# Four skip additions behind the convolution, and the statistics of odd mixed tiles over three engines

**Profile.** One profiled execution on the slowest core, in us unless ns is written; L12 is line 12 of the kernel. 1 busy time (PEld: TensorE's weight loads), 2 busy tenths in 40 slices (PEclk: granted clock), 3 DMA queues, 4 the chain that ended last, 5 costly groups with the idle time before them and its releaser, 6 DMA issues.

```text
span 619.9 us, 8640 instructions; the slowest of 8 cores (609.5 to 619.9 us)
## 1 busy us (share of the span) xinstructions
PE 556.2 (90%) x3297; PEld 380.0 (61%) x3297; DVE 533.0 (86%) x793; ACT 260.9 (42%) x292; POOL 259.8 (42%) x167
## 2 busy tenths in 40 slices
PE   1676899999999999997989999998999879888998
PEld 1453687887877888885657734444454445566665
DVE  2699599999998999999797379999798899899993
ACT  2755222232222322230423211114556658898981
POOL 1378986665675666740220100027577730300300
PEclk9898799999999999999899989998999979998999
DMA  6844069879897889881300700000000100000000
GB/s 195 261 136 108 1 85 139 122 99 122 105 108 105 86 111 90 99 84 24 85 1 2 187 1 1 1 0 2 0 1 1 69 0 2 2 3 1 2 19 18
DMA packets 24098, 38.37 MB, mean 62 GB/s; under 512 B 3605, under 2 KB 8469, under 8 KB 24058
## 3 DMA queue, kind: packets, MB, share of 16 engines
q1 hardware_dynamic: 24058, 37.83, 37.4%
HBM read 37.14 MB, written 0.69 MB: 61 GB/s over the span
## 4 chain that ended last, share of the span: by engine, by line
PE 29%; DVE 18%; issue 4%; ACT 1%; POOL 0%; DVEq 0%; ACTq 0%
PE psum L921 11%; DVE sb_work L1761 6%; PE psum L1610 2%; PE psum L1575 2%; PE psum L979 2%; PE psum L1564 2%; PE psum L948 2%; DVE sb_x L1095 1%; DVE sb_choice L1150 1%; PE psum L972 1%; DVE sb_stats L1101 1%; PE psum L1003 1%; PE psum L1593 1%; DVE sb_work L1241 1%; PE psum L1662 1%
## 5 line engine op out<-in xcount | busy, mean ns | idle before, releaser
L582 POOL TENSOR_TENSOR sb_region_c<-sb_region_a,sb_region_b 128x2048 f32<-128x2048 f32 x31 | 116.2, 3749 | 53.9 <-DVE sb_kv_low L639 53.3
L622 PE MATMUL psum<-sb_kv_high,sb_windows_high 128*128 128x512 f32 x320 | 126.2, 394 | 8.5 <-PEq L293 5.4
L921 PE MATMUL psum<-sb_region_d,sb_region_b 128*128 128x512 f32 x256 | 127.1, 622 | 3.3 <-DVE sb_work L1241 3.3
L571 ACT CAST sb_kv_high<-sb_region_c 128x2048 fp32r<-128x2048 f32 x31 | 59.1, 1908 | 161.5 <-PE psum L622 150.6
L622 PE MATMUL psum<-sb_kv_high,sb_windows_low 128*128 128x512 f32 x320 | 125.6, 392 | 0.0
L622 PE MATMUL psum<-sb_kv_low,sb_windows_high 128*128 128x512 f32 x320 | 125.5, 392 | 0.0
L1761 DVE TENSOR_SCALAR_CACHE_REDUCE sb_work<-psum,sb_small 128x1024 f32<-128x1024 f32 x64 | 79.7, 1276 | 1.9 <-PE psum L1564 1.5
L639 DVE TENSOR_TENSOR sb_kv_low<-sb_region_c,sb_kv_high 128x1792 fp32r<-128x1792 f32 x31 | 74.1, 2389 | 7.2 <-ACT sb_kv_high L571 7.2
L664 DVE TENSOR_TENSOR sb_region_c<-psum,sb_turned_ctx 128x2048 f32<-128x2048 f32 x31 | 71.0, 2292 | 6.7 <-PE psum L622 4.3
L622 PEld LDWEIGHTS psum<-sb_kv_high,sb_windows_high 128*128 128x128 f32 x320 | 60.7, 190 | 24.1 <-issue 11.5
L921 PEld LDWEIGHTS psum<-sb_region_d,sb_region_b 128*128 128x128 f32 x256 | 45.7, 197 | 42.2 <-issue 38.4
(11 more groups left out here) (248 smaller groups left out, 823.8 us busy)
## 6 DMA issues: line engine op xcount, KB each, us to landing
sb_windows_high<-k_parts SPq DMA_DIRECT2D x32, 256.0 KB, 6.2
sb_windows_low<-k_parts SPq DMA_DIRECT2D x32, 256.0 KB, 8.0
sb_x<-x SPq DMA_DIRECT2D x4, 1024.0 KB, 12.2
sb_region_c<-ctx SPq DMA_DIRECT2D x16, 256.0 KB, 7.8
sb_turned_ctx<-ctx_turned SPq DMA_DIRECT2D x32, 128.0 KB, 3.1
sb_region_d<-L_xattn_Wkv SPq DMA_DIRECT2D x4, 512.0 KB, 3.9
sb_keys<-L_ffn_weight SPq DMA_DIRECT2D x1, 1024.0 KB, 7.3
sb_x<-L_ffn_expert_w SPq DMA_DIRECT2D x1, 1024.0 KB
```

The lines of the kernel that those rows point to most:

```text
L571: nc.scalar.copy(m.kv_high[:, u, :], m.kv[:, u, :]).then_inc(kv_high, 1)
L582: nc.gpsimd.tensor_tensor(four(m.kv[:, g % 2, :]), v[:, :, g, :].unsqueeze(2).to_broadcast(shape), c[:, :, g, :].unsqueeze(3).to_broadcast ...
L622: last = nc.tensor.matmul(m.psum[:, NC * u + lc, :], weights, rows[:, u, chunk], start=(mc == 0 and n == 0), stop=(mc == lc and n == len(p ...
L921: last = nc.tensor.matmul(out[:, u, :], cT[:, c, t, :], m.w_kv[:, c, column:column + D], start=(c == 0), stop=(c == NC - 1 and n < NT))
```

**Timings so far.**

- time, median of 3 (lowest, highest): 621.77 us (618.41, 622.62)
- profiled execution: time, span of the slowest core: 621.85 us, 619.9 us
- busy: TensorE, VectorE, ScalarE, GpSimd: 90%, 86%, 42%, 42%
- the block of the convolution on this core: 64.7 to 293.2 us
- VectorE's conversion of the digit bits, the last work of the first block on it: 62.06 us, 1.13 us
- one mixed tile added to x (VectorE, L1095): 0.742 us
- ScalarE's pass over 128x512 with scale and shift (L498), median: 0.82 us
- GpSimd's product of 128x1 by 128x1 (L1968): 0.19 us
- a step of ROUTE on TensorE, from one to the next: 4.33 us

**Reference program.**

```python
# x: (8, 256, 512); per batch of the first mixer: v = layernorm(x), c = ctx_2048, 8 heads
def _L0_xattn_ref(v, k, bias, x1, x2, num_heads):
    kv = vr[:, :, :, None, :] * x2r[:, :, None, :, :]
    k_f = jnp.fft.rfft(k.astype(jnp.float32), n=fft_size)
    y = jnp.fft.irfft(jnp.fft.rfft(kv, n=fft_size) * k_f[None, :, None, None, :], n=fft_size)[..., :L]
    skip = bias.astype(jnp.float32).reshape(H, num_heads)[None, :, :, None, None]
    y = y + kv * skip
    out = jnp.einsum('bhijl,bhil->bhjl', y, x1r)
    return out.reshape(B, D, L)

x = x + jnp.tanh(g_xattn[0]) * _L0_xattn_ref(_layernorm(x, axis=-1), L0_xattn_k, fside_S2_0, ctx_2048, ctx_2048, 8)
x = x + jnp.tanh(g_ffn[0]) * _L0_ffn_ref(_layernorm(x, axis=-1), ...)     # routed experts
x = x + jnp.tanh(g_xattn[1]) * _L1_xattn_ref(_layernorm(x, axis=-1), ...)  # quantised attention
x = x + jnp.tanh(g_ffn[1]) * _L1_ffn_ref(_layernorm(x, axis=-1), ...)      # ternary weights
```

**Change tried.** GpSimd's additions of the last four tiles leave the first block and stand behind GpSimd's work of the convolution. The conversion of the digit bits moves to the start of the third stage, the splitting of the key bias on GpSimd from its start into ROUTE. In MIX an even tile keeps its `bn_stats` and `bn_aggr`. For an odd tile the addition to x also sums its rows (`accum_out`), GpSimd makes the mean and its negative from the sum, ScalarE sums the squares of what is left without the mean (`Square` with a bias and `accum_out`), and VectorE divides by the row length, for all odd tiles of a group at once.

```diff
--- before.py
+++ after.py
@@ -220,6 +220,7 @@
 
     m.k_bias_given, m.k_bias_rest = keys[0:3, 1536:2048], keys[0:3, 6144:6656]
     m.k_bias_parts = [keys[0:3, at:at + 256].bitcast(BF16) for at in (6656, 6912, 7168)]
+    m.squares = keys[:, 7424:7936]
     m.raw, m.quant = (keys[:, at:at + NC * D].rearrange("p (c n) -> p c n", c=NC) for at in (2048, 4096))
     m.keysT = [t.bitcast(BF16).rearrange("p (t h k) -> p t h k", t=NT // 2, h=HEADS)[0:3 * HD] for t in (keys[:], m.region_a[:])]
 
@@ -260,6 +261,7 @@
     skip_ready = sem("skip_ready")
     skip_added = sem("skip_added")
     TILES = [*range(0, NT, NQ), *range(1, NT, NQ)]
+    m.last_tiles = TILES[-GROUP:]
 
     def tiles_of(g):
 
@@ -403,7 +405,6 @@
 
 
             dve.wait_ge(small_loaded, 16 * len(smalls))
-            nc.vector.tensor_copy(m.bits_f[:, :, 0], m.bits[:, 0:STEPS, 0]).then_inc(consts_ready, 1)
 
         @block.gpsimd
         def _(pool):
@@ -423,8 +424,9 @@
             deviations(0)
             deviations(1)
             for g in range(GROUPS):
-                for t in range(GROUP * g, GROUP * (g + 1)):
-                    skip_add(t)
+                if g + 1 < GROUPS:
+                    for t in range(GROUP * g, GROUP * (g + 1)):
+                        skip_add(t)
                 if g + 2 < GROUPS:
                     deviations(g + 2)
 
@@ -595,6 +597,10 @@
                 split_last(g)
                 if g + 2 < NG:
                     form(g + 2)
+            for n, t in enumerate(m.last_tiles):
+
+
+                nc.gpsimd.tensor_tensor(m.x[:, t, :], m.x[:, t, :], m.skip_stage[:, n, :], ALU.add)
 
         @block.tensor
         def _(pe):
@@ -725,6 +731,8 @@
     k_high = sem("k_high")
     k_rest = sem("k_rest")
     keysT_done = sem("keysT_done")
+    means_ready = sem("mixed_means_ready")
+    squares_done = sem("mixed_squares_done")
     magnitudes_ready = sem("magnitudes_ready")
     keysT_taken = sem("keysT_taken")
     last_step = sem("last_keys_step")
@@ -875,6 +883,12 @@
                 pool.wait_ge(step, 8 - n)
             nc.gpsimd.memset(ones, 1.0).then_inc(step, 1)
 
+        def mean(r):
+
+            pool.wait_ge(mix_added, r + 1)
+            nc.gpsimd.tensor_scalar(m.stats[:, r, 1:2], m.stats[:, r, 0:1], -1.0 / D, None, ALU.mult).then_inc(means_ready, 1)
+            nc.gpsimd.tensor_scalar(m.mean_var[:, r, 0:1], m.stats[:, r, 0:1], 1.0 / D, None, ALU.mult).then_inc(means_ready, 1)
+
         def split(t):
             k, parts = by_head(m.k_work[t % K_BUFFERS]), m.k_parts[:, t % 2]
 
@@ -889,12 +903,15 @@
             pool.wait_ge(k_high, 2 * t + 2)
             nc.gpsimd.tensor_tensor(parts[:, :, 2, :], k, parts[:, :, 1, :], ALU.subtract).then_inc(k_rest, 1)
 
-        split_bias(m.k_bias_given, m.k_bias_rest, m.k_bias_parts, k_bias_loaded, k_bias_step)
         for b in range(END):
+            if b in MIX:
+                mean(PER * b + 1)
             if b == MIX.stop - 2:
-                deviations(slice(0, EARLY), 2 * EARLY + 2)
+                deviations(slice(0, EARLY), EARLY + 3)
             if b == MIX.stop - 1:
-                deviations(slice(EARLY, NT), 2 * NT + 2)
+                deviations(slice(EARLY, NT), NT + 4)
+            if b == ROUTE.start + 2:
+                split_bias(m.k_bias_given, m.k_bias_rest, m.k_bias_parts, k_bias_loaded, k_bias_step)
             if b == SOFTMAX:
                 pool.wait_ge(normed, NT - NQ)
                 place_bias(m.keys_bias, m.keys_ones, m.k_bias_parts, k_bias_step)
@@ -1093,7 +1110,7 @@
 
             dve.wait_ge(mixT_back, r + 1)
             nc.vector.scalar_tensor_tensor(m.x[:, r, :], TURNED[r % TURNS], m.gates[:, 0:1], m.x[:, r, :],
-                                           ALU.mult, ALU.add).then_inc(mix_added, 1)
+                                           ALU.mult, ALU.add, accum_out=m.stats[:, r, 0:1] if r % 2 else None).then_inc(mix_added, 1)
 
         def moments(r):
 
@@ -1102,10 +1119,13 @@
 
         def aggregate(tiles, counted):
 
-            dve.wait_ge(norm_stats, tiles.stop + counted)
-            for r in tiles:
+            by_squares = slice(tiles.start + 1, tiles.stop, 2)
+            dve.wait_ge(norm_stats, tiles.stop // 2 + counted)
+            for r in tiles[::2]:
                 nc.vector.bn_aggr(m.mean_var[:, r, :], m.stats[:, r, :]).then_inc(norm_stats, 1)
-            dve.wait_ge(norm_stats, tiles.stop + counted + len(tiles))
+            dve.wait_ge(squares_done, tiles.stop // 2)
+            nc.vector.tensor_scalar(m.mean_var[:, by_squares, 1], m.stats[:, by_squares, 2], 1.0 / D, None, ALU.mult).then_inc(norm_stats, 1)
+            dve.wait_ge(norm_stats, tiles.stop // 2 + counted + len(tiles) // 2 + 1)
             nc.vector.tensor_scalar(m.var_eps[:, tiles.start:tiles.stop], m.mean_var[:, tiles.start:tiles.stop, 1],
                                     LN_EPS, None, ALU.add).then_inc(norm_stats, 1)
 
@@ -1288,6 +1308,7 @@
                 nc.vector.tensor_scalar(m.v_top[:, c * P:(c + 1) * P], m.ident[:], v_inv[:, c:c + 1], None, ALU.mult).then_inc(v_amax_step, 1)
 
         nc.vector.memset(m.v_top[:], 0.0).then_inc(v_step, 1)
+        nc.vector.tensor_copy(m.bits_f[:, :, 0], m.bits[:, 0:STEPS, 0])
         nc.vector.tensor_copy(m.cand[:, 0, :], m.bits[:, 0, :]).then_inc(cand_ready, 1)
         for b in range(END):
             if b == MIX.stop - 1:
@@ -1296,13 +1317,12 @@
             if b in MIX:
                 for r in range(PER * b, PER * (b + 1)):
                     add_mixed(r)
-                    if r:
+                    if r % 2:
                         moments(r - 1)
                 if b == MIX.stop - 3:
                     aggregate(range(0, EARLY), 1)
                 if b == MIX.stop - 1:
-                    moments(NT - 1)
-                    aggregate(range(EARLY, NT), EARLY + 1)
+                    aggregate(range(EARLY, NT), EARLY // 2 + 2)
             if b in ROUTE:
                 for i in range(PER * (b - ROUTE.start), PER * (b - ROUTE.start + 1)):
                     if i + 3 < NT:
@@ -1356,6 +1376,13 @@
                 act.wait_ge(mixT_back, r - 1)
             nc.scalar.copy(m.mix_stage[:, r % 2, :].rearrange("p (c k) -> p c k", c=NC), mixT[:, :, r, :]).then_inc(staged, 1)
 
+        def squares(r):
+
+            act.wait_ge(means_ready, r + 1)
+            if r > 1:
+                act.wait_ge(squares_done, r // 2)
+            nc.scalar.activation(m.squares, m.x[:, r, :], ACT.Square, bias=m.stats[:, r, 1:2], accum_out=m.stats[:, r, 2:3]).then_inc(squares_done, 1)
+
         def take_magnitudes(t):
 
             act.wait_ge(values_taken, t + 1)
@@ -1395,6 +1422,10 @@
             if b in MIX:
                 for r in range(PER * b + 2, min(PER * (b + 1) + 2, NT)):
                     stage_mixed(r)
+                if b:
+                    squares(PER * b - 1)
+                if b == MIX.stop - 1:
+                    squares(NT - 1)
             if b in ROUTE:
                 for i in range(PER * (b - ROUTE.start), PER * (b - ROUTE.start + 1)):
                     take_normed(i)
```

**Estimate beforehand.** The prediction took TensorE's pace as the limit in the convolution and behind the mixed stage; 621.8 less 2.2 (boundary) less 0.8 (mixed stage) gave 618.8 us, range 615.8 to 621.8.

**After the run.** Run time went down by 1.3%.

The changed kernel took 614.0 us (median; 613.1 in its shortest run) against 622.2 us before on the same chip: ratio 0.9871, 95% interval 0.9838 to 0.9905, so 8.0 us less (5.9 to 10.1). The forecast was 618.8 us, 615.8 to 621.8.

The account below looks back on a forecast made before the run.

Parts of the forecast that it names:

- The boundary: Between loading stage and convolution: without GpSimd's four additions VectorE's last gated product ends the stage, 2.2 us earlier.
- The additions' new place: Last step of the convolution, where GpSimd has nothing to do: the four skip additions should be hidden there.
- The mixed stage: Seven statistics less save 4.3 us of VectorE's time; little is usable, some 0.8 us of gain is left.
- a wait for GpSimd's power: Mixed stage: GpSimd's power over the first ten tiles ends near 317.8 as before; VectorE waits about 1.7 us for it.
- ScalarE's last square: End of the mixed stage: the square of tile 15 delays ScalarE's copies of turned tiles, cutting 1.2 us to 0.8.
- the feared wait of TensorE in every step: Mixed stage, strongest opposite case: longer statistics chain, 0.6 us lost in six steps, stage 3.6 us later, kernel about 623 us.
- From there TensorE is the limit and the 0.8 us lasts: Behind the mixed stage: TensorE sets the pace, so the 0.8 us gained stays to the kernel's end.

**Why the prediction had two of the three gains and missed the size.**

The forecast was 621.8 - 2.2 - 0.8 = 618.8 us; the changed kernel took 614.0 us in its first runs (8.0 us less, 5.9 to 10.1) and 615.7 us in later ones (6.7 us less, 5.1 to 8.3). The main cause of what was measured is the pair of gains that was forecast, 2.7 us at the boundary and 1.1 us in the mixed stage, and with them a third that was not: about 1.2 us behind the softmax, where TensorE's clock falls less often because the same work stands 1.1 us earlier behind the convolution. The first 8.0 us also hold a difference of 1.8 us in the mean of the cores, inside the convolution, that the change didn't make.

**The boundary (2.2 us forecast).** The step was right: GpSimd's four additions ended the first stage, the barrier passed their end on to TensorE, and nothing else came in their place. The term was too small. TensorE's idle time ahead of the convolution went from 5.43 to 2.75 us, 2.7 us, on every core. The missing 0.5 us is nearly all VectorE's own: the subtraction of 128x2048 that runs in this stretch took 2.69 us beside GpSimd's additions, on the 24 cores traced with them, and 2.27 us on the 32 traced without them. This is the line of the kernel before (core 4):

```profile
58.13 2.69 DVE L383 TENSOR_TENSOR sb_kv_low<-sb_region_d,sb_kv_high 128x2048 fp32r<-128x2048 f32 x1
```

The addition of 128x512 beside it was slowed as well: 3.31 us, against 1.25 us for the last two. VectorE's conversion of the digit bits took 1.13 us beside the additions and 0.11 us in its new place. A bound taken from VectorE's rows still held the cost of the neighbour that was taken away. The Trainium skill (GPSIMD Engine Reference, section Specifications) says that GpSimd shares its SBUF interfaces with VectorE and contends with VectorE instructions that have two SBUF inputs; the trace agrees, 2.69 against 2.27 us. With this part alone the kernel was 2.9 us faster (1.8 to 4.1).

**The additions' new place (hidden, forecast).** Right: they ran from 273.2 to 280.0 us, while the convolution went on to 287.4 us on that core, and the convolution took the same 218.3 us as on the cores of before that had no waits in it.

**The mixed stage (0.8 us forecast).** VectorE's seven saved statistics were to bring the turned tiles 1.2 us earlier, since a wait for GpSimd's power would eat up the rest, and ScalarE's last square was to cost 0.4 us. These steps were right one by one, and the feared wait of TensorE in every step did not come. TensorE's pace of 2.6 us for a step held up to the end instead of breaking at the sixth; VectorE then waited for GpSimd's power (1.24 us measured, 1.7 forecast), and the first turned tile of ROUTE came 1.40 us earlier in the mean of eight cores (1.2 forecast). ScalarE's square of the last tile gave 0.29 us back (0.4 forecast). In sum 1.1 us. With this part alone the kernel was 3.1 us faster (1.6 to 4.6), and 1.1 us of the mean core's gain stood behind the softmax.

**"From there TensorE is the limit and the 0.8 us lasts."** This is the step that failed: the prediction took the time behind the routing as fixed, at no cost and no gain, and the runs showed it 1.2 us shorter in the mean of the cores. TensorE is the limit there, but its speed isn't fixed. The work behind the softmax is the same on every core, with the same idle times; yet the clock falls to the lower level at some of them on one core and not on the next. This is the idle time near +72 us (72 us behind the softmax) and the four products behind it on a core before the change:

```profile
428.97 3.49 PE L921 MATMUL psum<-sb_region_d,sb_region_b 128*128 128x512 f32 x4 [2.06 <-DVE sb_work L1241]
```

and on a core of the changed kernel:

```profile
419.36 1.98 PE L938 MATMUL psum<-sb_region_d,sb_region_b 128*128 128x512 f32 x4 [2.06 <-DVE sb_work L1261]
```

The wait is 2.06 us in both; the products take 3.49 us in one and 1.98 us in the other. The granted clock of the stretches around the softmax and around these products (the column behind GpSimd's busy time; 1.00 is the higher of the two levels, 0.50 the lower, and 0.72 a mix), before, core 4:

```profile
356.00:362.00 6.00, 6.00 (x12) 2.38 (x12) 3.21 (x8) 1.05 (x2) 0.00 (x0) 0.72 0.06 19
427.00:433.00 6.00, 4.03 (x17) 2.08 (x18) 5.79 (x9) 1.61 (x3) 3.64 (x5) 0.72 0.01 3
```

and of the changed kernel, core 4:

```profile
348.00:354.00 6.00, 5.88 (x16) 2.33 (x16) 4.60 (x14) 1.04 (x2) 0.00 (x0) 1.00 0.00 0
419.00:425.00 6.00, 5.64 (x30) 3.10 (x31) 5.65 (x10) 3.48 (x4) 3.75 (x3) 1.00 0.01 3
```

A core with both falls takes about 264 us behind the softmax, one with neither about 260 us. With the old mixed stage 25 falls came in 32 chances (two places, sixteen cores of two executions), with the new one 19 in 48, and the stretch took 263.0 and 262.9 us against 261.3, 261.9 and 262.1 us: 1.2 us less. That the position decides, and not what the new statistics do, is shown by the counts from both sides. The changed kernel with 24 idle products, whose results nobody reads, on TensorE ahead of the routing, which puts it 1.1 us later, had 14 falls in 16 and 263.9 us behind the softmax; its gain over the kernel before shrank to 2.2 us (1.0 to 3.5). The kernel before with 38 such products, 2.2 us later, had 3 falls in 16 and 260.9 us there; it was 1.3 us slower (0.0 to 2.7), an interval that also holds the full 2.2 us, so here the count shows it and the time does not. The same kind of idle products brought falls into one kernel and took them out of the other, so it isn't they that make them.

The traces say more than the counts. The clock of every core also falls once in the mixed stage, 2 to 5 us behind the convolution's last product, and the time from this fall to the softmax sorts all 56 cores of the seven executions, without an exception and whichever statistics the kernel had: at 59.2 to 60.1 us and at 63.0 to 63.7 us both falls followed (21 cores), at 60.5 to 60.8 and at 63.8 us only the one at the softmax (5), at 61.0 to 61.9 and at 65.2 us only the one near +72 us (14), at 62.1 to 62.6 and at 65.5 to 65.8 us neither (16). The kernel before had 61.1 to 63.7 us, the changed one 59.2 to 62.6. So what decides is where the work lies against the moments at which that core's clock changes.

The Trainium skill (TensorE: Matmul & The Clock Gate, Part 1: The HAM clock gate) says that how many products of the same kernel run at the lower clock changes from run to run with the phase of the gate's monitor when the kernel starts. The traces show the like far inside a kernel: in one execution of the changed kernel the same four products took 1.98 us on core 4 and 3.54 us on core 7.

**What was a draw.** The first two profiles also differ by 1.8 us inside the convolution. On four cores of before, TensorE waited in it for reasons that the profile gives as issue; the windows' transfers took 6.2 and 8.0 us to land on the slowest core's page of before, 4.1 and 4.5 us on that of the changed kernel. First the kernel before, then the changed one:

```profile
sb_windows_high<-k_parts SPq DMA_DIRECT2D x32, 256.0 KB, 6.2
sb_windows_low<-k_parts SPq DMA_DIRECT2D x32, 256.0 KB, 8.0
```

```profile
sb_windows_high<-k_parts SPq DMA_DIRECT2D x32, 256.0 KB, 4.1
sb_windows_low<-k_parts SPq DMA_DIRECT2D x32, 256.0 KB, 4.5
```

A later execution of the changed kernel had such waits too (220.1 us in the mean, up to 222.0), and the mixed stage alone, with the old boundary, had almost none (218.4 us). So they don't belong to the change. Late landings go with them in every trace: on the 20 cores of the seven executions whose convolution took 219.0 us or more, the transfers of the low windows took 6.9 to 8.0 us in the median between 66 and 280 us, on the other 36 cores 4.3 to 6.8 us. That the late landings are the cause, and what makes them late, was not tested.

**The range.** 615.8 us was the lower end; its 3 us around the sum came from doubts about the two terms, and the stretches that the change doesn't touch were taken as fixed, though they alone differ by 4 us from core to core.

**What stays open.** 2.7 + 1.1 + 1.2 = 5.0 us, just below the interval of what the whole change measured on the chip where each half was also measured alone, 6.7 us (5.1 to 8.3). The kernel's time is that of its slowest core, and the clock falls at later places as well; which of them make the rest was not settled.

**What to carry to other kernels.**

Where a stage ends at a barrier, take the last engine's work out of it if a later stage has room, and price it by the next engine's end with that engine's own contention removed as well. Where the clock falls on some cores and not on others behind the same work, a shift of one or two microseconds can gain or lose about two more behind it (261.8 to 263.9 us in one kernel, 263.0 to 260.9 us in the other): look at the granted clock of several cores at the same instruction, and give such a change a wider range. To find out whether a small gain is real or a better position, put the saved time back as idle products and count again.

**What the runs showed of the hardware.**

- The same four products of TensorE after the same idle time of 2.06 us took 1.98 us or 3.5 to 3.6 us, and which of the two went with the position of the work: 14 falls of the clock in 16 chances, or 3 in 16, for a shift by idle products alone. The time from the clock's fall in the mixed stage to the softmax told for each of 56 cores which falls followed.
- VectorE's subtraction of 128x2048 from two operands in SBUF took 2.69 us beside GpSimd's additions and 2.27 us without them, its conversion of 128x15 took 1.13 and 0.11 us, and GpSimd's addition beside the subtraction 3.31 us against 1.25 us.
- The lower clock at the convolution's start cost nothing. Before, its first products ran at the lower level (granted clock 0.50 between 64 and 70 us on core 4), on the slowest core after the change at the full one, and the convolution took 218.3 us on cores of both that had no waits for windows; its second step can't start before the first parts from GpSimd, ScalarE and VectorE are there. TensorE came to it 2.2 us early at the full clock and waited for VectorE, in this line of the changed kernel (in total, times, longest):

```profile
PE psum L628 <- DVE sb_kv_low L645: 2.2, 1, 2.2
```

- The sum of a row that VectorE takes along (`accum_out`) was 0.08 us of its own beside 0.75 us for the addition; ScalarE's took 0.19 us beside 0.72 us.
